# A two-axis transform with twiddle factors, an MLP over pairs of chunks on quarters of TensorE, and a batch norm folded into weights

## Chip, cores, metric

One core of a Trainium2 chip runs one program. The metric is the device time of one execution in microseconds. All arrays are fp32 in HBM.

## The reference, cut to what matters

```python
# x: (32, 48, 56, 56); B images, C = 48 channels, N = 3136 tokens
x = x + window_attention(bn(x)) @ proj            # batch statistics over B and N
h = gelu(conv1x1(bn(x, gamma2, beta2), mlp_w1, mlp_b1))     # 48 -> 192
x = x + conv1x1(h, mlp_w2, mlp_b2)                          # 192 -> 48
t = to_tokens(x)                                  # (32, 3136, 48)
h = relu(bn1(ln(t) @ w1.T))                       # 48 -> 96, running statistics
X = fft(h, axis=1, norm='ortho')                  # over the 3136 tokens
xr = relu(X.real * rd - X.imag * idg + rb)
xi = relu(X.imag * rd + X.real * idg + ib)
y = ifft(xr + 1j * xi, axis=1, norm='ortho').real
t = t + bn2(y @ w2.T)                             # 96 -> 48
t = t + ffn(ln(t))                                # e5m2 products, f16 sums, 48 -> 192 -> 48
```

## The kernel before

Three parts follow one another, each a block of five engine programs. The first takes the batch statistics of x (from L286), the second runs the window attention and writes x_mid to HBM (from L375), the third (from L688) does the rest. Images go in 16 pairs: image b of a pair lies on partitions 64b to 64b+47, channels on partitions, tokens along the free axis in seven chunks of CH = 448.

The third part is a software pipeline of 18 rounds, written out by `rounds` (L755): `body(f, m, t)` works on three pairs at once, the front f, the middle m, one behind it, and the tail t, two behind. 14 of the 18 rounds have all three. The order on each engine is that of the program text; every step has a semaphore (`Step`), and a planner (`bank_of`, `freed`, L715 to L752) gives each tile its PSUM bank in rotation (0 to 5 for front and tail, 6 and 7 for the middle) and names the evacuation that frees it.

A round has four stages in the order of the text:

- **F**: nine steps. For the tail: centre, square, variance, Ln and Exp on ScalarE, then VectorE writes `ffn_in`. For the middle: `dft2`, the gates, `mixer_out`.
- **MLP**: nine steps. For the front pair a chunk a step: `mlp_in` (batch norm on ScalarE, L845), `mlp_up` (two products that use 64 rows each, one over all 128), GELU, `mlp_down` (one full product, two in column halves), `mlp_out` (residual, VectorE). For the tail: `ffn_up`, `ffn_hidden`, `ffn_down`, `ffn_out`, and GpSimd's last add. For the middle: the gates of image 1.
- **A**: nine steps, `layernorm` of the front into `ring` beside the first `idft2` tiles of the middle; the late ones (`Z_LATE`) follow.
- **M**: `mixer_in` and `dft1` of the front, `idft1` of the middle between the tiles of `dft1`.

The transform of 3136 = 64 x 49 tokens is a prime-factor one: index maps modulo 64 and 49 take the place of twiddle factors. Because of them the layer norm is written twice, one period after the other, into `ring` ("two_periods"): VectorE writes the first, GpSimd (L818) and ScalarE (L963) copy it to the second. `mixer_in` reads its stationary operand from it with a stride of 49 elements. On the way back GpSimd clears all of `ring` (L827), ScalarE writes the products of `idft1` into it by a skewed pattern (L979), VectorE adds the first period to `xb` (L1279), GpSimd the second (L832). Since h is real, only K1 = 33 of 64 lines of the first axis are kept; both images make 66. A gate tile holds 5 lines of 49, for each of the two images in turn: 14 tiles. On the gates ScalarE makes two scaled copies (L880) and two relus (L889), VectorE four sums (L1222, L1226) and two joins (L1236).

All matrix products of the third part go through `mm` (L1006); an fp32 product is two pairs of LDWEIGHTS and MATMUL. The output partitions of a product say which columns of the array its stationary operand takes.

## Time and profile before

| | |
|---|---|
| Median of 3 runs | 3314.78 us (3313.95 to 3318.06) |
| The profiled execution: its own time | 3318.35 us |
| its span | 3316.6 us |
| TensorE busy | 2918.0 us |
| ScalarE, VectorE, GpSimd busy | 2211.1, 2150.2, 789.0 us |
| mean granted TensorE clock | 0.978 |

The span is from the first to the last instruction. PE is the matrix product of TensorE, PEld its weight loads, DVE VectorE, ACT ScalarE, POOL GpSimd, SP SyncE. In brackets behind a row of a timeline stands how long the engine was idle before it, and what ended that. A stationary operand of fp32 with R rows and S columns is written R*S.

### The profile page before, as it was taken

To read this page: it belongs to the slowest core of one execution; us is meant where nothing else is said; L and a number is where in the kernel's file an instruction comes from. 1 tells how busy PE (TensorE), PEld (TensorE's weight loads), DVE (VectorE), ACT (ScalarE), POOL (GpSimd) and SP (SyncE) were. 2 spreads that over 40 slices of the span, in tenths; PEclk is the share of its full clock that TensorE was granted. 3 is DMA by queue.
4 is the path that set the end of the run, shared out by engine and by line. 5 is a ranking of instruction groups with operands and counts; after the bars stand their busy time and mean duration, and the time that the engine had idled before them with its cause. 6 is when DMAs were issued, how large, how long until landed. Compare 5 with 4: busy or idle time off the path is not lost.

```text
span 3316.6 us, 118416 instructions
## 1 busy us (share of the span) xinstructions
PE 2918.0 (88%) x48232; PEld 2114.2 (64%) x48232; DVE 2150.2 (65%) x4050; ACT 2211.1 (67%) x4561; POOL 789.0 (24%) x837
## 2 busy tenths in 40 slices
PE   0089999999999789989999899899998999999987
PEld 0067777777777367567576675665756757657574
DVE  3568888888888344664755746647567475584666
ACT  0067777777777555775766757758677577685764
POOL 3022222222222402122221221222212212222123
PEclk9999999999999889999999999999999999999998
DMA  6822222222222100100101001010010010100000
GB/s 118 134 55 65 61 64 65 60 65 65 61 64 64 33 6 12 31 8 25 30 2 31 14 19 30 4 29 20 13 31 12 21 30 2 31 16 17 20 7 25
DMA packets 145984, 121.42 MB, mean 37 GB/s; under 512 B 106016, under 2 KB 139808, under 8 KB 144032
## 3 DMA queue, kind: packets, MB, share of 16 engines
q1 hardware_dynamic: 137504, 98.03, 13.7%
q0 software_dynamic: 8192, 19.28, 1.8%
q8 instruction: 213, 3.49, 0.4%
q14 instruction: 75, 0.61, 0.1%
HBM read 78.70 MB, written 38.54 MB: 35 GB/s over the span
## 4 chain that ended last, share of the span: by engine, by line
PE 34%; ACT 13%; DVE 12%; issue 4%; POOL 3%; DMA 0%; DVEq 0%; ACTq 0%; POOLq 0%; SPq 0%
PE bank L1006 34%; DVE tokens_tail L1279 4%; ACT gate_t L880 3%; ACT var_rstd L865 2%; POOL two_periods L827 2%; ACT gate_u L889 1%; DVE gate_t L1226 1%; DVE gate_u L1222 1%; DVE ffn_hidden L1262 1%; ACT ffn_y L907 1%; DVE ffn_y L1258 1%; ACT two_periods L979 1%; DVE gated L1236 1%; ACT squares L857 1%; ACT mlp_in L845 1%
## 5 line engine op out<-in xcount | busy, mean ns | idle before, releaser
L1006 PEld LDWEIGHTS bank<-constants,dft 113*96 113x96 f32 x2112 | 230.7, 177 | 145.3 <-issue 76.0
L804 POOL TENSOR_TENSOR out_chunk<-tokens_tail,ffn_o 128x448 f32<-128x448 f32 x112 | 116.4, 1039 | 863.2 <-DVE ffn_o L1267 863.2
L1006 PE MATMUL bank<-constants,dft 113*96 113x98 f32 x2112 | 239.1, 263 | 54.7 <-DVE gate_t L1226 43.9
L1320 DVE COPY dft<-bank 128x462 f32<-128x462 f32 x128 | 82.0, 640 | 303.9 <-PE bank L1006 303.9
L620 DVE TENSOR_REDUCE max<-bank 98x16 f32<-98x784 f32 x256 | 248.3, 970 | 43.2 <-PE bank L539 43.2
L623 DVE TENSOR_TENSOR shifted<-bank,max 98x784 f32<-98x784 f32 x256 | 249.9, 976 | 32.8
L880 ACT ACTIVATE gate_t<-bank,weights 96x245 f32<-96x245 f32 (+1 forms) x448 | 218.1, 540 | 78.9 <-PE bank L1006 78.9
L1006 PE MATMUL bank<-mlp_in,weights 64*128 64x448 f32 (+1 forms) x672 | 230.5, 602 | 45.5 <-DVE tokens_front L1251 29.1
L425 POOL TENSOR_TENSOR x_mid_group<-proj_out,x_residual 128x392 f32<-128x392 f32 x128 | 129.6, 1012 | 562.0 <-DVE proj_out L644 558.5
L1006 PEld LDWEIGHTS bank<-constants,mixer_out 98*33 98x33 f32 x6144 | 201.1, 155 | 93.1 <-issue 76.1
L857 ACT ACTIVATE squares<-bank 128x448 f32<-128x448 f32 x224 | 120.3, 537 | 189.2 <-PE bank L1006 189.1
L465 ACT ACTIVATE probsT<-bank 113x392 f32<-113x392 f32 x512 | 229.8, 510 | 17.4 <-PE bank L550 5.3
L539 PEld LDWEIGHTS bank<-k,q 64*98 64x98 f32 x4096 | 204.1, 163 | 43.3 <-issue 43.1
L550 PE MATMUL bank<-constants,shifted 98*128 98x98 f32 x2048 | 228.7, 255 | 1.6 <-DVE shifted L623 1.6
L1006 PE MATMUL bank<-constants,mixer_out 98*33 98x49 f32 x6144 | 215.2, 226 | 15.3 <-DVE idft L1272 8.0
L1006 PEld LDWEIGHTS bank<-wa,gated 96*98 96x98 f32 x2112 | 199.7, 171 | 44.6 <-DVE gate_t L1226 35.3
L1204 DVE SCALAR_TENSOR_TENSOR two_periods<-bank,constants,var_rstd 128x448 f32<-128x448 f32 x112 | 76.6, 684 | 226.7 <-ACT var_rstd L868 226.7
L539 PE MATMUL bank<-k,q 64*98 64x98 f32 x4096 | 221.7, 255 | 2.0 <-ACT k L449 0.8
L1006 PE MATMUL bank<-wa,gated 96*98 96x48 f32 x2112 | 205.3, 253 | 18.0 <-DVE gate_t L1226 17.7
L1006 PE MATMUL bank<-squares,constants 128*128 128x448 f32 x448 | 208.8, 560 | 12.2 <-ACT var_rstd L865 12.1
L851 ACT ACTIVATE mlp_hidden<-bank 128x448 f32<-128x448 f32 x336 | 168.1, 555 | 68.5 <-PE bank L1006 68.3
L1006 PE MATMUL bank<-mlp_hidden,weights 128*64 128x448 f32 (+1 forms) x672 | 205.0, 560 | 0.0
(126 smaller groups left out, 6593.4 us busy)
## 6 DMA issues: line engine op xcount, KB each, us to landing
x_stats_in<-x_dram SPq DMA_DIRECT2D x32, 588.0 KB, 10.3
x_group<-x_dram SPq DMA_DIRECT2D x256, 73.5 KB, 2.6
x_residual<-x_dram SPq DMA_DIRECT2D x256, 73.5 KB, 1.9
x_mid<-x_mid_group POOLq DMA_DIRECT2D x256, 73.5 KB, 2.1
xmid_chunk<-x_mid SPq DMA_DIRECT2D x224, 84.0 KB, 2.1
out_dram<-out_chunk SPq DMA_DIRECT2D x224, 84.0 KB, 1.9
weights<-weights_dram SPq DMA_DIRECT2D x1, 1121.0 KB, 5.3
constants<-constants_dram SPq DMA_DIRECT2D x1, 471.0 KB, 8.4
```

The source lines that it names most:

```text
L425: nc.gpsimd.tensor_tensor(xm[:, o, :], xt[:, o, :], res[:, e, :], ALU.add)\
L465: nc.scalar.activation(pt[PROW, e, r, :, b, :, :].rearrange("p h w t -> p w h t"), T[r][PROW, 0:2 * W4 * WT].rearrange("p (w h t) -> p w h ...
L539: ins = nc.tensor.matmul(psum[0:2 * WT, 2 * b + r, n * 2 * WT:(n + 1) * 2 * WT], q[own, e, b, n, :, :].rearrange("p h t -> p (h t)"), k[ow ...
L550: ins = nc.tensor.transpose(T[r][:, n * 2 * WT:(n + 1) * 2 * WT], p[0:2 * WT, b, r, n, :, :].rearrange("p s t -> p (s t)"), c("ident")[0:2 ...
L620: nc.vector.tensor_reduce(top, src, AX.X, ALU.max).then_inc(mxs.sem, 1)
L623: nc.vector.tensor_tensor(p[0:2 * WT, b, :, :, :, 0:WT].rearrange("p r w s t -> p r (w s) t"), src, top.unsqueeze(3).to_broadcast([2 * WT, ...
L804: nc.gpsimd.tensor_tensor(ob[:, k % 2, :], xb[:, tok], o16[:, k % 2, :], ALU.add)\
L851: nc.scalar.activation(hid[:, k % 2, j, :], bank_of["up", HB * k + j][:, 0:CH], ACT.Gelu)\
L857: nc.scalar.activation(sq[:, n % (LAG + 1), :], bank_of["xc" + ln, n][:, 0:CH], ACT.Square)\
L880: nc.scalar.activation(tr[:, n % TR, j, 0:cnt * N2].rearrange("p (k f) -> p k f", f=N2), xr[:, :, 0, :], ACT.Identity, bias=w(bi, slice(0, ...
L1006: return nc.tensor.matmul(dst, lhs, rhs, start=start, stop=stop)
L1279: nc.vector.scalar_tensor_tensor(xb[:, tok], ring[:, tok], c2o[:, :], xb[:, tok], ALU.add, ALU.add).then_inc(c1_s.sem, 1)
```

## The change

The sizes become NA = 49 and NJ = 64: token n = 64a + j. `dft1` transforms over a for each j and keeps K1 = 25 lines of 49; `dft2` transforms over j with one matrix for each line k1, into which the twiddle factors are multiplied (`f2`, 25 x 128 columns); `idft1` has them in its own matrices (`i2`, 64 x 49). Both tables are a new input of 3.24 MB (128 partitions x 6336 fp32), loaded by SyncE at the head of the third part, ahead of the first x_mid chunks.

- The layer norm of the front is written by one VectorE instruction for each chunk into `ln[p, j, a]`; the ring, its copies, its clearing and the skewed writes go. `mixer_in` has 64 x 2 products of 96 moving columns instead of 49 x 2, with 49 stationary columns that lie side by side.
- `dft1`: 96 x 2 products, 64 stationary and 50 moving columns (was 49 and 66). `dft2`: 50 products of 128 moving columns (was 66 of 98). `mixer_out`: 50 x 2 of 64 stationary columns (was 66 of 98). `idft2`: 48 x 4 of 25 adjacent stationary and 64 moving columns, each in its quarter of the columns (was 48 x 4 of 33 strided, and 49, in halves). `idft1`: 64 x 2 of 49 moving columns, on 64 rows and 64 columns each, image 0 of one tile beside image 1 of the tile before it (was 49 x 2 of 64, 97 rows).
- Gate tiles hold 4 lines of 64: 13 tiles, 7 in stage F, 6 in stage MLP. Six `idft2` tiles of 8 channels, all beside the layer norm; none is late.
- VectorE adds each `idft1` tile to `xb` straight from PSUM (`residual`), in M between its `dft1` copies; ScalarE and GpSimd have no part in it.
- `w1` is multiplied by the batch norm's scale and its bias row filled on the chip, once (`fold`). `mlp_in` goes; `mlp_up` reads the x_mid chunk, of which GpSimd sets the bias row to one once.
- `mlp_up` and `mlp_down` treat hidden lines 128 to 191 of two chunks together, as four products of 64 rows by 64 columns; chunk 6 stays alone. Down projections are issued for chunks 0 and 1, 2 and 3, 4 and 5, 6 at steps 3, 5, 7, 8. Eight hidden slots form a ring.
- Weights that are only needed for preparing lie in a buffer of the first part, with a DMA of their own.

```diff
-H_T = [(s, min(5, N2 - s)) for s in range(0, N2, 5)]
-A_T = [(s, min(7, MH - s)) for s in range(0, MH, 7)]
-X_T = [(s, min(5, K1 - s)) for s in range(0, K1, 5)]
-Z_T = [(s, min(10, C - s)) for s in range(0, C, 10)]
+H_T = tiles_of(NJ, 5)
+A_T = tiles_of(MH, 10)
+X_T = tiles_of(NQ, 4)
+T_T = tiles_of(NQ, 8)
+Z_T = tiles_of(C, 8)
+Y_T = tiles_of(NJ, 10)
...
+                sp.dma_start(f2[:, :, :].rearrange("p k j -> p (k j)"), twiddles[:, 0:TW_F2]).then_inc(s_tw, 16)
...
 def gelu(f, k):
-                    for j in range(HB):
-                        act.wait_ge(up_ps.sem, up_ps.done(f, HB * k + j))
+                    for u in hidden_of(k):
+                        act.wait_ge(up_ps.sem, up_ps.done(f, u))
+                        if HB * NCH * f + u >= HR:
+                            rnd, v = divmod(HB * NCH * f + u - HR, HB * NCH)
+                            act.wait_ge(dn_ps.sem, dn_ps.done(rnd, min(2 * (v // 6) + 1, NCH - 1)))
...
 def mlp_up(f, k):
+                    elif k % 2:
+                        for half in range(2):
+                            for b in range(2):
+                                own = slice(64 * b, 64 * b + 64)
+                                ins = mm(bank_of["up", here[2 + b]][64 * half:64 * half + 64, 0:CH],
+                                         w("w1", own)[:, 128 + 64 * b:192 + 64 * b],
+                                         xmi[own, (k - 1 + half) % XR, :])
...
 def mlp_down(f, n):
+                    for b in range(2):
+                        for half in range(2):
+                            own = slice(64 * half, 64 * half + 64)
+                            ins = mm(bank_of["down", chunks[half]][64 * b:64 * b + 64, 0:CH],
+                                     w("w2", own)[:, 64 + 64 * half:128 + 64 * half],
+                                     hid[own, hid_slot(f, hidden_of(chunks[1])[2 + b]), :], False, True)
...
 def mixer_in(f, n):
-                            ins = mm(bank_of["h", n][64 * b:64 * b + N1, r * MH:(r + 1) * MH],
-                                     ring[:, at:at + N2 * (N1 - 1) + 1:N2], wa1[:, b, :])
+                            ins = mm(bank_of["h", n][64 * b:64 * b + NA, r * MH:(r + 1) * MH], ln[:, s + r, :],
+                                     wa1[:, b, :])
...
 def idft2(m, n):
+                        for b in range(2):
+                            for ri in range(2):
+                                at = 64 * b + 32 * ri
+                                ins = mm(bank_of["z", n][at:at + K1, r * NJ:(r + 1) * NJ],
+                                         tm[:, s + r, K1 * b:K1 * b + K1], c("i1")[:, ri * NJ:(ri + 1) * NJ])
...
 def idft1(m, n):
+                            if 0 <= n - b < NY and r < Y_T[n - b][1]:
+                                own = slice(64 * b, 64 * b + 64)
+                                ins = mm(bank_of["y", n - b][64 * b:64 * b + C, r * NA:(r + 1) * NA],
+                                         z[own, Y_T[n - b][0] + r, :], i2[own, Y_T[n - b][0] + r, :])
...
                     if f is not None:
-                        pe.wait_ge(dup_s.sem, dup_s.done(f))
-                        pe.wait_ge(dup2_s.sem, dup2_s.done(f))
+                        pe.wait_ge(ln_s["A"].sem, ln_s["A"].done(f))
...
                 pe.wait_ge(s_psum, len(bank))
+                pe.wait_ge(s_fold, 3)
+                mm(bank[0][:, 0:256], fold[:, :], w("w1")).then_inc(s_fold, 1)
+                pe.wait_ge(s_tw, 32)
+                pe.wait_ge(s_fold, 5)
                 rounds(pe, body)
...
+                def residual(m, n):
+                    s, cnt = Y_T[n]
+                    tok = xb[:, :].rearrange("p (a j) -> p a j", j=NJ)[:, :, s:s + cnt]
+                    dve.wait_ge(y_ps.sem, y_ps.done(m, n))
+                    nc.vector.scalar_tensor_tensor(
+                        tok, bank_of["y", n][:, 0:cnt * NA].rearrange("p (j a) -> p a j", a=NA), c2o[:, :], tok,
+                        ALU.add, ALU.add).then_inc(c2_s.sem, 1)
```

## Rows read from the trace of the kernel before

**Rows 1.** The page: the span, and the busy time of each engine
```profile
span 3316.6 us, 118416 instructions
PE 2918.0 (88%) x48232; PEld 2114.2 (64%) x48232; DVE 2150.2 (65%) x4050; ACT 2211.1 (67%) x4561; POOL 789.0 (24%) x837
```
**Rows 2.** Busy time by stretch: length, PE, PEld, DVE, ACT, POOL, clock, DMA, GB/s
```profile
1843.19:1870.19 27.00, 23.59 (x135) 16.34 (x135) 21.43 (x49) 21.37 (x48) 6.53 (x5) 0.87 0.00 1
1870.19:1919.45 49.26, 45.54 (x259) 23.64 (x259) 39.43 (x100) 42.53 (x94) 11.13 (x14) 1.00 0.11 31
1919.45:1947.47 28.02, 27.07 (x440) 19.35 (x438) 11.17 (x19) 13.73 (x25) 2.80 (x5) 1.00 0.13 36
1947.47:1977.95 30.48, 28.13 (x783) 27.85 (x780) 9.89 (x14) 16.10 (x23) 8.76 (x4) 1.00 0.02 3
1306.56:3181.30 1874.74, 1726.87 (x22484) 1206.68 (x22485) 1146.64 (x2508) 1311.82 (x2646) 409.19 (x379) 0.99 0.07 19
```
**Rows 3.** Timeline of TensorE, end of F and two steps of MLP: start us, us
```profile
1866.85 1.67 PE L1006 MATMUL bank<-squares,constants 128*128 128x448 f32 x4
...
1896.48 1.85 PE L1006 MATMUL bank<-wa,gated 96*98 96x48 f32 x20
1898.17 0.73 PE L1006 MATMUL bank<-ffn_hidden,fw_e5m 128*128 128x448 fp8e5 x3
1898.74 1.82 PE L1006 MATMUL bank<-mlp_hidden,weights 128*128 128x448 f32 x6
1900.49 0.74 PE L1006 MATMUL bank<-ffn_in,fw_e5m 128*128 128x448 fp8e5 x3
1901.16 1.97 PE L1006 MATMUL bank<-mlp_in,weights 64*128 64x448 f32 x6
1902.97 1.01 PE L1006 MATMUL bank<-constants,dft 113*96 113x98 f32 x10
```
**Rows 4.** Timeline of TensorE, stages A and M of the same round
```profile
1940.28 1.43 PE L1006 MATMUL bank<-constants,mixer_out 98*33 98x49 f32 x40
1941.64 1.77 PE L1006 MATMUL bank<-squares,constants 128*128 128x448 f32 x4
...
1947.47 11.27 PE L1006 MATMUL bank<-wa,two_periods 128*64 128x96 f32 x195
...
1965.36 0.99 PE L1006 MATMUL bank<-constants,idft 97*48 97x64 f32 x28 [1.72 <-ACT two_periods L979]
...
1971.76 0.95 PE L1006 MATMUL bank<-constants,idft 97*48 97x64 f32 x28
1972.54 4.77 PE L1006 MATMUL bank<-constants,mixer_in 128*49 128x66 f32 x160
```
**Rows 5.** Groups by form: busy us, mean ns of one; idle before them (attention, 128 window groups)
```profile
L523 PE MATMUL bank<-weights,xn_group 128*49 128x48 f32 x4096 | 121.4, 212 | 0.0
L514 PE MATMUL bank<-xn_group,weights 64*64 64x196 f32 x2048 | 115.9, 342 | 13.6 <-DVE xn_group L630 13.6
L572 PE MATMUL bank<-probsT,v 113*32 113x49 f32 x8192 | 114.7, 207 | 0.0
```
**Rows 6.** Groups by form: the batch norm of the MLP on ScalarE
```profile
L845 ACT ACTIVATE mlp_in<-xmid_chunk,bn_bias,bn_scale 128x448 f32<-128x448 f32 x112 | 86.6, 773 | 17.3 <-DMA xmid_chunk<-x_mid 17.2
```
**Rows 7.** Timeline of TensorE, first round, mixer_in
```profile
1159.34 12.24 PE L1006 MATMUL bank<-wa,two_periods 128*64 128x96 f32 x196 [3.15 <-ACT two_periods L963]
```
**Rows 8.** Timelines of VectorE and TensorE, from M into F
```profile
1838.98 8.65 DVE L1279 SCALAR_TENSOR_TENSOR tokens_tail<-two_periods,bn_offset_col,tokens_tail 128x448 f32<-128x448 f32 x7 [1.13 <-ACT two_periods L979]
...
1849.21 1.95 PE L1006 MATMUL bank<-constants,dft 113*96 113x98 f32 x10 [2.56 <-DVE gate_t L1226]
```
**Rows 9.** The first loads of the run (columns of rows 2), and TensorE's first product
```profile
8.00:10.00 2.00, 0.00 (x0) 0.00 (x0) 0.00 (x0) 0.00 (x0) 0.00 (x0) 1.00 0.95 391
...
1112.43 3.66 PE L1006 MATMUL bank<-mlp_in,weights 64*128 64x448 f32 x6 [7.84 <-ACT mlp_in L845]
```
**Rows 10.** Timeline of weight loads, first round, the column halves of a down projection
```profile
1132.49 0.20 PEld L1006 LDWEIGHTS bank<-mlp_hidden,weights 128*64 128x64 f32 x4 [0.65 <-issue]
```

More of the change, by code:

```diff
@@ L83 @@
 W_AT, W_N = offsets(W_COLS)
+P_AT, P_N = offsets(P_COLS)
 C_AT, C_N = offsets(C_COLS)
@@ L924, in body @@
                         if m is not None:
-                            for k in T_AFTER.get(n + 1, ()) if n + 1 < NX else ():
+                            for k in T_AFTER[n + 1] if n + 1 < X1 else ():
                                 mixer_out(m, k)
-                        if f is not None and n in (3, 4):
-                            mlp_in(f, n - 3)
                     if t is not None:
@@ L936, in body @@
                             gelu(f, n - 1)
-                        if m is not None and n < NX:
-                            gates(m, NX + n)
-                            for k in T_AFTER.get(NX + n, ()):
+                        if m is not None and X1 + n < NX:
+                            gates(m, X1 + n)
+                            for k in T_AFTER[X1 + n]:
                                 mixer_out(m, k)
@@ new lines, in mlp_down @@
+                def mlp_down(f, n):
+                    chunks = downs(n)
+                    for k in chunks:
+                        free("down", k)
+                    pe.wait_ge(gel.sem, gel.done(f, hidden_of(chunks[-1])[-1]))
+                    for k in chunks:
+                        for b in range(2):
+                            mm(bank_of["down", k][64 * b:64 * b + 64, 0:CH], w("w2")[:, 0:64],
+                               hid[:, hid_slot(f, hidden_of(k)[b]), :], True, False)
+                    if len(chunks) == 1:
+                        k = chunks[0]
+                        mm(bank_of["down", k][:, 0:CH], w("w2")[:, 64:192], hid[:, hid_slot(f, hidden_of(k)[2]), :],
+                           False, True).then_inc(dn_ps.sem, 1)
+                        return
+                    for b in range(2):
+                        for half in range(2):
[3 more added lines that the diff above has]
+                                     hid[own, hid_slot(f, hidden_of(chunks[1])[2 + b]), :], False, True)
+                            if b:
+                                ins.then_inc(dn_ps.sem, 1)
@@ L1152, in body @@
                             mlp_up(f, n - 1)
-                        if m is not None and n < NX:
-                            dft2(m, NX + n)
-                            for k in T_AFTER.get(NX + n, ()):
+                        if m is not None and X1 + n < NX:
+                            dft2(m, X1 + n)
+                            for k in T_AFTER[X1 + n]:
                                 mixer_out(m, k)
@@ L1187, in body @@
                             dft1(f, n)
-                        if m is not None and 3 <= n <= len(Y_T):
-                            idft1(m, n - 1)
+                        if m is not None and n + 2 <= NY:
+                            idft1(m, n + 2)
                     if f is not None:
```

430 lines of the change are left out of this document (204 added, 226 removed).

## The prediction

> **What bounds the kernel now.** I read three views in this order: the page for the span, the busy time by stage, and the timelines of TensorE. The span is 3316.6 us and TensorE is busy for 88% of it [rows 1]. From 1306.56 on come 14 like rounds, 1874.74 us in all, 133.9 us each [rows 2]: whatever the change does to one such round counts 14 times. The statistics and the window attention ahead of them are not touched. One round of 134.76 us splits into four stages [rows 2]: F (layer norm of the tail pair beside the first gates of the middle pair), MLP, A (layer norm of the front pair beside idft2), and M (mixer_in, dft1, idft1). The reader is to see that TensorE is busy for 45.5 of 49.3 us, 27.1 of 28.0 and 28.1 of 30.5 in the last three: it sets them. In F it shows 23.6 of 27.0 at a granted clock of 0.87, and VectorE and ScalarE 21.4 each, so there it is the chain from one gate tile to the next. But in MLP ScalarE has 42.5 and VectorE 39.4 us: taking more than that off TensorE is worth nothing while they stay.
>
> What an instruction of TensorE costs is the distance between starts, and the last of a group shows 0.17 us more (idft1: 0.95 us, next start after 0.78) [rows 4]. A full pass of 448 columns costs 0.37 us among its like and 0.44 where forms alternate; the six instructions of a down projection, two full passes and two pairs, cost 1.75 us [rows 3]. A mixer_out instruction (98 stationary, 48 moving columns) costs 85 to 87 ns, dft2 (98 moving) 84 [rows 3], idft2 34, mixer_in 57, dft1 29, idft1 28 [rows 4].
>
> **The change, part by part, for one round.**
>
> MLP. Six groups of two passes replace eight for each of three pairs of chunks, since the last 64 hidden lines of two chunks run as four quarters at once. Does this hold? The q/k projection has just this pattern, 16 instructions of 64x64 with 196 columns, 0.163 us of columns each at full clock: 115.9/128 = 0.91 us a group, against 2.6 us in turn [rows 5]. So four run together. -6 x 0.88 = -5.3 us. mixer_out goes from 66 instructions of 87 ns to 96 of half the width in two column groups. The nearest row is the v projection (49 stationary, 48 moving): 121.4/128 = 0.95 us for 32, so 24 to 30 ns each [rows 5]; I take 28, and 5.8 becomes 2.7. dft2 has 66 x 85 ns, then 44 x 111 (85 x 128/98): 5.6 becomes 4.9. TensorE's 45.5 falls to 36.4. ScalarE loses five mlp_in of 0.77 us [rows 6], 0.67 between starts, and one gate tile in 14 (1.5 us): 42.5 to 37.6. VectorE loses that tile, 2.2 us: 37.2. So three engines stand level, and the stage can't end before 37.6. It had 3.7 us without TensorE when one engine was clearly ahead; to that comes 1.2 us, mostly because the GELU of the last chunk waits for the down projections of chunks 4 and 5 to free its slot. I take 42.5, bounds 38.5 and 47.3.
>
> A. idft2 goes from 384 instructions in two column groups (12.7 us) to 384 in four. Attention's value product is that form, 64 instructions of 32 x 49 in four groups: 114.7/128 = 0.90 us with its tail [rows 5]. With 64 columns, (0.90 - 0.17) x 64/49 = 0.95 us for a tile of 64, and 6.0 for six with changes of form: -6.7. The late mixer_out, 26 x 87 ns, becomes 40 x 28: -1.2. But before, three late idft2 tiles hid the last layer norm, and now nothing is left there: mixer_in waits for Ln, Exp and VectorE after the last variance. In the first round, which has no idft2, that wait is 3.15 us [rows 7], with a copy and its hand-off (0.75) in it that go; +2.4. Stage: 28.0 - 6.7 - 1.2 + 2.4 = 22.5.
>
> M. mixer_in: 256 instructions for 195, but the stationary columns now lie side by side. At 57 ns the old ones are dearer than 96 moving columns in two groups (40): I hold the stride of 49 responsible. At 42 it is 10.8 against 11.1: -0.3 (bounds 10.2 and 14.8). dft1: 384 with 50 moving and 64 stationary columns at 28 ns, 10.8 against 11.1: -0.3. idft1: 256 instructions, in pairs of quarters at 23.5 ns, the first tile alone at 43: 6.6 against 5.5, +1.1. VectorE adds y to xb straight from PSUM between its dft copies; ScalarE's y copies, the clearing of their buffer and the 1.72 us that TensorE waits for them [rows 4] are gone: -1.7. Some 13 changes between 128-row and quarter tiling, +1.0. And the wait ahead of it costs clock: in the first round mixer_in takes 12.24 us after its wait against 11.27 [rows 4, 7], so 1.0 lost; an instruction of 42 ns loses more by running at 80 than one of 57 does: 1.0 x 0.47/0.29 = +1.6. Stage: 30.5 + 1.4 = 31.9, say 32.0.
>
> F. VectorE ends 8.65 us of residual at 1847.6, and only then sums the gates; dft2 waits 2.56 us for that, and its ten instructions take 1.95 us at the low clock [rows 8]. After the change the residual is done inside M and the gates start some 2.3 us earlier. -2.3, and -1.3 for two mlp_in, +0.6 for tiles of 256 for 245: 24.0 (bounds 22 and 26). GpSimd's adds, copies and clearing lay beside other work and are worth nothing in themselves.
>
> Round: 24.0 + 42.5 + 22.5 + 32.0 = 121.0, so -13.8, 14 times: -193. The round with no tail gains the MLP, A and M terms, -9; the one with no front F, A and one gate tile, -11; the last no longer follows GpSimd's seven adds, -6. The first saves 5.3 in its MLP, but now waits at its head for 3.24 MB of twiddles, queued ahead of the x_mid chunks: at the 391 GB/s of the first loads 8.3 us, at two thirds of it 12.5, from about 1107.5, against the first product at 1112.43 [rows 9]; the fold (four small steps) and the preset of xmi lie under that. +7, net +1 with the dearer M. Sum: 3316.6 - 193 - 25 = 3098.6 us of span. The profiled execution's own time, 3318.35, is 1.8 above its span, and the median of the runs 3.6 below that: **3097 us**.
>
> **Rivals.** A: MLP doesn't shrink by the sum. ScalarE and VectorE, 37.6 and 37.2, feed each other in order, and the pairs make the work lumpy; the stage ends at 47.3. For it: it would idle 9.7 us, and three level engines are the case in which such chains show. +4.8 x 14: 3164 us. B: it closes up to 39 and the 2.4 us wait costs no clock: -5.1 x 14, 3025 us. C: the change doesn't do what it says, quarters go in turn: six sets x (4 x 0.75 - 0.85) = +12.9 on TensorE, MLP at 53: +10.8 x 15: 3259 us. Against it stand the q/k rows.
>
> D: every change of tiling costs the whole 0.17 us by which a group's duration exceeds the distance, because nothing of the next overlaps it. Some 16 changes more than now, of which 1.0 us is in the sum: +1.8 x 15, 3124 us. For it: passes cost 0.44 instead of 0.37 where forms alternate; against it: that is 0.07, not 0.17. The Trainium skill (TensorEngine Tiling (Array Packing), Key Properties) says that changing the tiling mode drains TensorE. By that rule D's time comes out.
>
> E, on the other side: stationary loads of 64 columns go one at a time though their column groups differ. mixer_in shows just that rate now, 57 ns. It decides in dft1 and mixer_out, 584 instructions a round: at 55 ns +15.8 a round, +221, and +32 in the other rounds: **3350 us**, slower. From 51 ns on nothing of the gain is left. Against it: four loads of 64 columns of the down projection take 0.20 us together [rows 10], about half of four in turn; and dft1 runs at 29 with 49 columns. The Trainium skill (TensorE: Matmul & The Clock Gate, LDWEIGHTS (loading the stationary operand)) gives a load its columns / 1.2 ns, an estimated 53 ns for 64; by it, with loads in turn, the sum would be E's.
>
> **Numbers.** Forecast 0.46, A 0.22, B 0.17, C 0.05, D 0.06, E 0.04. 3020 to 3180 holds the forecast, A, D and B. Two tenths of a per cent is about what a measurement here can tell. Faster by more than it: 0.96; within it: 0.01; slower: 0.03.
>
> **What would show it.** Rounds of about 121 us; MLP near 42 with the three engines busy 36 to 38; idft2 tiles of 0.95 us; dft1 near 28 ns; a wait of about 2.4 us ahead of mixer_in and a low clock in it; VectorE free at the head of F. Wrong would be: quarters not together, dft1 over 40 ns, or MLP over 47 us.

## The result, and the profile after

The changed kernel takes **3193.52 us** (median of 4 runs, 3189.45 to 3205.06) against 3314.36 for the kernel before: ratio 0.9641, 95% interval 0.9614 to 0.9669. The direction was forecast, the size was not: the forecast was 3097, and 3193.5 lies 13.5 us above the top of the range. The profiled execution took 3189.45 us, its span is 3187.8.

Read the 14 like rounds first, then one round by stage. Columns: stretch, its length, busy time (instructions) of TensorE, weight loads, VectorE, ScalarE and GpSimd, granted clock, DMA share, GB/s. The first line is all 14 rounds, the second the first round's MLP (which has no other stream beside it); the next four are F, MLP, A and M of one of them; the last is an MLP stage of another round.

```profile
1297.94:3065.03 1767.09, 1557.78 (x25004) 1020.01 (x25005) 1048.44 (x2338) 1117.89 (x2366) 157.97 (x196) 0.98 0.08 21
1112.11:1145.15 33.04, 24.76 (x109) 6.79 (x109) 4.51 (x7) 12.81 (x23) 3.37 (x7) 0.80 0.10 28
1928.50:1950.58 22.08, 20.06 (x148) 12.78 (x149) 17.76 (x45) 20.04 (x46) 0.00 (x0) 1.00 0.00 1
1950.58:2000.43 49.85, 40.98 (x323) 18.75 (x322) 37.51 (x97) 36.95 (x84) 11.28 (x14) 0.97 0.10 28
2000.43:2022.65 22.22, 18.74 (x421) 10.52 (x421) 10.86 (x15) 12.69 (x23) 0.00 (x0) 1.00 0.18 50
2022.65:2055.36 32.71, 32.16 (x896) 31.21 (x897) 8.78 (x13) 10.18 (x17) 0.00 (x0) 0.95 0.02 4
...
1825.31:1873.57 48.26, 39.41 (x323) 18.12 (x322) 37.51 (x97) 36.93 (x84) 11.28 (x14) 1.00 0.10 28
```

A round is 1767.09/14 = 126.2 us, against 133.9 before [rows 2]. Means of the 14, taken from the first start of each stage in TensorE's timeline: F 22.1, MLP 49.3, A 22.2, M 32.6. Here A begins at the first product of its layer norm. The forecast and [rows 2] end MLP one group of products earlier, at the first product of A's program, which is `idft2` before (its row reads `mixer_out`) and a late tile of `mixer_out` after (its row reads `gated`). Both places in both kernels, the kernel before first:

```profile
1919.45 1.36 PE L1006 MATMUL bank<-constants,mixer_out 98*33 98x49 f32 x40
1920.74 1.02 PE L1006 MATMUL bank<-tokens_front,constants 128*128 128x448 f32 x2
```
```profile
1998.90 1.14 PE L991 MATMUL bank<-wa,gated 96*64 96x48 f32 x32
2000.43 0.99 PE L991 MATMUL bank<-tokens_front,constants 128*128 128x448 f32 x2 [0.39 <-DVE tokens_front L1272]
```

With the forecast's boundary the means are F 22.1, MLP 47.8, A 23.7, M 32.6, against 24.0, 42.5, 22.5, 32.0 forecast. So the reader is to see one stage that failed. MLP fell by 1.5 us (from 49.3 with this boundary; with the other, from 50.6 to 49.3) where 6.8 were forecast, though in a stage at full clock (1825.31 to 1872.04) ScalarE fell to 36.8 us and VectorE to 36.7, as reckoned (37.6 and 37.2). TensorE fell from 45.5 to 38.3, less than reckoned (36.4). The stage lengths from here to the end of the experiments have the boundary at A's layer norm.

What TensorE waits for in that stage, from its timeline (start us, us, work, and in brackets the idle time before it and its releaser):

```profile
1957.05 1.14 PE L991 MATMUL bank<-wa,gated 96*64 96x48 f32 x32 [1.35 <-DVE gate_t L1247]
...
1961.72 0.98 PE L991 MATMUL bank<-xmid_chunk,weights 64*64 64x448 f32 x8 [1.34 <-ACT ffn_y L912]
...
1968.93 2.64 PE L991 MATMUL bank<-mlp_hidden,weights 128*64 128x448 f32 x16
1971.50 0.74 PE L991 MATMUL bank<-ffn_in,fw_e5m 128*128 128x448 fp8e5 x3
1974.46 3.05 PE L991 MATMUL bank<-xmid_chunk,weights 64*128 64x448 f32 x12 [2.22 <-DVE tokens_front L1272]
1977.44 1.59 PE L991 MATMUL bank<-forward_twiddles,dft 128*96 128x128 f32 x8
...
1988.57 1.94 PE L991 MATMUL bank<-xmid_chunk,weights 64*128 64x448 f32 x12 [1.69 <-DVE tokens_front L1272]
...
1997.05 1.92 PE L991 MATMUL bank<-mlp_hidden,weights 128*64 128x448 f32 x6 [0.84 <-ACT mlp_hidden L856]
```

The down projection of chunks 0 and 1 is done at 1971.5. The next up projection needs its bank, which VectorE frees with the residual (L1272). VectorE's own timeline says when it gets there:

```profile
1971.16 0.47 DVE L1243 SCALAR_TENSOR_TENSOR gate_u<-bank,weights,gate_t 96x256 f32<-96x256 f32 x1
...
1973.40 0.33 DVE L1288 TENSOR_SCALAR ffn_o<-ffn_o,fb 128x448 f16<-128x448 f16 x1
1973.64 1.27 DVE L1272 SCALAR_TENSOR_TENSOR tokens_front<-bank,weights,xmid_chunk 128x448 f32<-128x448 f32 x2
...
1980.12 0.48 DVE L1243 SCALAR_TENSOR_TENSOR gate_u<-bank,weights,gate_t 96x256 f32<-96x256 f32 x1 [2.81 <-ACT gate_t L885]
```

It comes to the residual behind a whole gate tile, 2.1 us after the down projection's end. TensorE then runs the up projection (1974.46) and only behind it dft2 (1977.44); ScalarE makes `gate_t` of that, and VectorE, which had made TensorE wait, now waits 2.81 us itself. That is a loop of orders: no engine is full, and each idles once.

The clock takes part too. In this round TensorE starts at about half of full clock (1.2 of 2.4 GHz) after the 2.71 us wait ahead of mixer_in (first two lines) and after the 2.22 us wait (last line):

```profile
2019.90:2022.65 2.75, 0.04 (x2) 0.01 (x1) 2.17 (x3) 1.67 (x3) 0.00 (x0) 1.00 0.00 0
2022.65:2026.00 3.35, 3.35 (x44) 3.35 (x46) 0.00 (x0) 0.66 (x1) 0.00 (x0) 0.53 0.03 5
...
1974.40:1978.00 3.60, 3.54 (x15) 1.19 (x16) 2.59 (x7) 1.42 (x3) 1.04 (x2) 0.59 0.51 142
```

It costs an MLP stage 1.6 us (49.85 against 48.26 above, the one at granted clock 0.97, the other at 1.00). It does not follow every such wait: five of the 14 MLP stages run at 1.00, and the one shown has waits of 2.22 and 1.69 us in the same places.

### The profile page after: what moved, and what is told of

It reads as the page before. It is cut to its first block, busy times and chain, and to the rows that moved or that the text cites. A ratio compares the mean times of both kernels' runs of the same rounds, so it can differ in the third digit from the quotient of the medians.

```text
span 3187.8 us, 123533 instructions
## 1 busy us (share of the span) xinstructions
PE 2714.2 (85%) x51114; PEld 1894.8 (59%) x51114; DVE 2046.0 (64%) x3862; ACT 1989.9 (62%) x4241; POOL 490.7 (15%) x626
## 4 chain that ended last, share of the span: by engine, by line
PE 34%; DVE 17%; ACT 9%; issue 5%; POOL 1%; DVEq 0%; POOLq 0%; ACTq 0%
PE bank L991 34%; DVE gate_t L1247 3%; DVE ffn_hidden L1283 3%; ACT gate_t L885 3%; DVE gate_u L1243 2%; DVE gated L1257 2%; DVE ffn_y L1279 2%; ACT var_rstd L870 2%; ACT gate_u L894 1%; DVE tokens_front L1272 1%; ACT squares L862 1%; DVE ffn_o L1288 1%; ACT var_rstd L873 1%; ACT ffn_y L912 1%; DVE mixer_tokens L1223 1%
## 5 line engine op out<-in xcount | busy, mean ns | idle before, releaser
L991 PEld LDWEIGHTS bank<-forward_twiddles,dft 128*96 128x96 f32 x1600 | 191.9, 168 | 140.0 <-issue 78.9
L991 PE MATMUL bank<-xmid_chunk,weights 64*128 64x448 f32 (+2 forms) x864 | 190.5, 632 | 83.2 <-DVE tokens_front L1272 58.6
L991 PE MATMUL bank<-forward_twiddles,dft 128*96 128x128 f32 x1600 | 225.2, 285 | 31.5 <-DVE gate_t L1247 22.6
L885 ACT ACTIVATE gate_t<-bank,weights 96x256 f32<-96x256 f32 (+1 forms) x416 | 209.6, 563 | 45.4 <-PE bank L991 44.7
L1301 DVE SCALAR_TENSOR_TENSOR tokens_tail<-bank,bn_offset_col,tokens_tail 128x490 f32<-128x490 f32 (+1 forms) x112 | 76.5, 683 | 247.2 <-PE bank L991 247.1
L991 PE MATMUL bank<-wa,mixer_tokens 128*49 128x96 f32 x4096 | 197.4, 265 | 43.5 <-DVE mixer_tokens L1223 43.5
L991 PEld LDWEIGHTS bank<-wa,mixer_tokens 128*49 128x49 f32 x4096 | 194.1, 137 | 55.1 <-DVE mixer_tokens L1223 55.1
L1243 DVE SCALAR_TENSOR_TENSOR gate_u<-bank,weights,gate_t 96x256 f32<-96x256 f32 (+1 forms) x208 | 97.1, 467 | 165.5 <-ACT gate_t L885 165.4
L991 PE MATMUL bank<-constants,mixer_in 113*64 113x50 f32 x6144 | 201.2, 223 | 0.7 <-ACT mixer_in L963 0.7
L555 PEld LDWEIGHTS bank<-constants,shifted 98*128 98x128 f32 x2048 | 180.8, 141 | 21.4 <-DVE shifted L628 2.6
```

The source lines that it names most:

```text
L555: ins = nc.tensor.transpose(T[r][:, n * 2 * WT:(n + 1) * 2 * WT], p[0:2 * WT, b, r, n, :, :].rearrange("p s t -> p (s t)"), c("ident")[0:2 ...
L885: nc.scalar.activation(tr[:, n % TR, j, 0:cnt * NJ].rearrange("p (k f) -> p k f", f=NJ), xr[:, :, 0, :], ACT.Identity, bias=w(bi, slice(0, ...
L991: return nc.tensor.matmul(dst, lhs, rhs, start=start, stop=stop)
L1243: nc.vector.scalar_tensor_tensor(tile(ur, j), xi, col, tile(tr, j), ALU.mult, ALU.add)\
```

## The experiments

Two theories at first. **V:** VectorE has no slack, so what stands behind it is late. **P:** the pairs cost what they save (two down projections at once, a ring of eight hidden tiles, ScalarE's order). The runs forced a third, **O**, the loop of orders told above. Each kernel is the changed one with the edit shown, unless it says otherwise; each edit's time is given with its ratio to the kernel before (the changed kernel's is 0.9641).

**1. Chunk by chunk.**
```
-                return range(3 * k, 3 * k + 2) if k % 2 == 0 else range(3 * k - 1, 3 * k + 3)
+                return range(3 * k, 3 * k + 3)
...
-                return [n - 3, n - 2] if n % 2 and n > 2 else []
+                return [n - 2] if n > 1 else []
```
`mlp_up` and `mlp_down` treat each chunk as in the kernel before, and the ring has six hidden tiles instead of eight.

> The changed kernel with the channel MLP chunk by chunk again (eight full passes for two chunks instead of six), the new transform and the folded weights kept. Theory P (the pairing itself: lumps, the rotation of banks, the ring of eight hidden tiles, ScalarE's order) says that the MLP stage gets shorter without the pairs although TensorE has 5.3 us more to do in it: 44 to 46 us instead of 48.3, about 3140 to 3170 us, and the MLP of the first full round returns from 33.0 to about 31. Theory V (VectorE has no slack in the stage, and what stands behind it is late, paired or not) says that the stage stays at 47.5 to 49, 3185 to 3205 us. Theory S (TensorE's saving was real and came through) says 3193.5 + 14 x 5.3, about 3265 us.

Measured: 3162.43 us, 0.9537 (0.9521 to 0.9553), so 31 us faster without the pairs. MLP stages of 48.07, all alike and at full clock:

```profile
1945.90:1993.98 48.08, 43.50 (x300) 21.06 (x298) 38.20 (x97) 37.63 (x84) 11.17 (x14) 1.00 0.11 30
```

TensorE is busy 4.1 us longer (43.5 for 39.4) in a stage no longer than before. M is 31.06 in ten rounds of 14 and 32.7 in four: the rest of the gain is clock. TensorE waits the same 2.71 us ahead of mixer_in in all 14. The first line is of a round of the ten, the second of one of the four:

```profile
1892.73 10.77 PE L987 MATMUL bank<-wa,mixer_tokens 128*49 128x96 f32 x256 [2.71 <-DVE mixer_tokens L1193]
2016.19 12.42 PE L987 MATMUL bank<-wa,mixer_tokens 128*49 128x96 f32 x256 [2.71 <-DVE mixer_tokens L1193]
```

Theory S (the saving came through) is out. The 44 to 46 of theory P did not come either.

**2. Nine hidden tiles.**
```
-HR = 8
+HR = 9
```


> The changed kernel with nine hidden tiles in the ring instead of eight, so that the last GELU waits for an older down projection. Theory P says that this one wait (3.23 us of ScalarE at the end of the stage, with the evacuation of the FFN's last product behind it) is on the path: 1.5 to 3 us a round, 3150 to 3172 us. Theory V says that VectorE comes to its last steps late for other reasons, and gives 0 to 0.7 us a round: 3183 to 3194 us.

3161.29 us, 0.9538 (0.9522 to 0.9554). MLP 48.3, M 31.8 on average. The last GELU's 3.23 us wait was on the path, but half of what it returned came as clock in M. The waits of 2.22 to 2.57 and 1.69 us for the residuals stay.

**3. The residual early** (VectorE's step).
```
+                        if t is not None and 0 < n < NCH:
+                            ffn_hidden(t, n)
                         if f is not None and n <= NCH:
-                            for k in downs(n - 1):
+                            for k in downs(n):
                                 mlp_out(f, k)
-                        if t is not None and 0 < n < NCH:
-                            ffn_hidden(t, n)
```


> The changed kernel with VectorE's order changed in one place: the residual of a pair of chunks stands behind the FFN's hidden tiles of the same step, ahead of the gate sums, no longer at the head of the next step. Theory V says that the 2.22 and 1.69 us that TensorE waits for that residual in the middle of the stage are its loss: both waits fall to under 0.5, the MLP stage from 48.3 to 45 to 46.5, 3150 to 3175 us. Theory P says that VectorE then stands and waits for the down projection of the pair and everything behind it is later: within 1 us a round, 3180 to 3207 us.

3194.27 us, 0.9644 (0.9628 to 0.9660): nothing. The timeline of TensorE shows why:

```profile
1971.83 1.94 PE L991 MATMUL bank<-xmid_chunk,weights 64*128 64x448 f32 x12 [0.21 <-DVE tokens_front L1272]
...
1979.57 1.27 PE L991 MATMUL bank<-wa,gated 96*64 96x48 f32 x32 [1.87 <-DVE gate_t L1247]
```

The two waits for the residual fall to 0.21 us, as theory V asked, and 1.87 us for `gate_t` takes their place. The lateness was handed to the next thing in VectorE's order. Theory V in its first form, that these waits were the loss, fell here.

**4. A lighter VectorE, first try.**
```
-  nc.vector.tensor_scalar(y16[:, j, :], y16[:, j, :], fb1[:, j:j + 1], 0.0, ALU.add, ALU.max)
+  nc.vector.tensor_scalar(y16[:, j, 0:8], y16[:, j, 0:8], fb1[:, j:j + 1], 0.0, ALU.add, ALU.max)
```


> The changed kernel with the FFN's bias and ReLU on 8 of the 448 columns of each hidden tile; the rest of the bias and the ReLU is left out of the output. It takes some 0.35 to 0.6 us each off 21 instructions of VectorE in the MLP stage, 8 to 11 of its 37.5 us. Theory V says that the stage follows VectorE until ScalarE's 37 us and its waits stop it: 43 to 45 us, 3115 to 3150 us. Theory P says that the pairs and ScalarE's order still hold it: 47 to 48.3, 3175 to 3194 us.

3185.44 us, 0.9608 (0.9592 to 0.9624). The probe was too weak: an instruction of 8 columns still takes 0.22 us where 448 take 0.33, so VectorE lost 1.8 us (35.7 for 37.5 in the stage) and not 8. It decides nothing.

**5. The gate tile first** (TensorE; ScalarE's order likewise, gates and mixer_out ahead of the GELU).
```
+                        if m is not None and X1 + n < NX:
+                            dft2(m, X1 + n)
+                            for k in T_AFTER[X1 + n]:
+                                mixer_out(m, k)
                         if f is not None and 0 < n <= NCH:
                             mlp_up(f, n - 1)
-                        if m is not None and X1 + n < NX:
-                            dft2(m, X1 + n)
-                            for k in T_AFTER[X1 + n]:
-                                mixer_out(m, k)
```


> The changed kernel with the gate tile of each step (dft2, mixer_out on TensorE, their gate instructions on ScalarE) ahead of the channel MLP's up projection and GELU in each engine's order, no longer behind them. Theory O (a loop of orders: the up projection waits for the residual of a pair, VectorE comes to that residual behind its gate sums, those wait for dft2, and dft2 stands behind the up projection) says that the wait for the residual then costs the gates nothing: the MLP stage from 48.3 to 44 to 46.5, 3140 to 3170 us. Theory V (VectorE's own work fills the stage) says that the order changes nothing: 3185 to 3200 us.

3153.92 us, 0.9524 (0.9508 to 0.9540), 40 us faster. MLP 47.3 on average, M 32.2. The waits for the residuals are 0.39 and 0.74 us; a new one of 2.48 us stands at the head of the stage, where nothing is left to hide the first gate tile:

```profile
1945.57 1.63 PE L991 MATMUL bank<-wa,gated 96*64 96x48 f32 x32 [2.48 <-DVE gate_t L1247]
...
1963.10 1.94 PE L991 MATMUL bank<-xmid_chunk,weights 64*128 64x448 f32 x12 [0.39 <-DVE tokens_front L1272]
```

The same instructions in another order, and the waits of the loop fall: that is theory O's sign. The total is inside its range, the stage (44 to 46.5 expected) is not; the rest of the 40 us came from M's clock and the other rounds.

**6. Two idft2 tiles late.**
```
-BESIDE_LN = ... + [[("z", n)] for n in range(NZ)] + [[]]
+BESIDE_LN = ... + [[("z", n)] for n in range(4)] + [[]] * 3
+Z_LATE = range(4, NZ)
```
TensorE and VectorE do `Z_LATE` behind the last variance product and the last layer norm.

> The changed kernel with the last two of six idft2 tiles moved behind the last variance product, so that they lie in TensorE's wait for the last layer norm (2.71 us). If that wait is empty time and A goes by TensorE, A plus wait falls by 1.6 to 2.1 us a round, and mixer_in begins with a busier TensorE, so that it may also keep its full clock (another 1.0 to 1.7 us): 14 to 15 times 1.6 to 3.7, 3138 to 3170 us. If instead the chain of each layer norm (square, variance, Ln, Exp, product) sets A, the two tiles only leave holes where they stood: 3185 to 3197 us.

3142.98 us, 0.9485 (0.9469 to 0.9500), 50 us faster. A and M of one round, and mixer_in in TensorE's timeline:

```profile
1985.30:2005.64 20.34, 18.45 (x421) 10.54 (x421) 9.81 (x14) 12.47 (x23) 0.00 (x0) 1.00 0.19 55
2005.64:2036.70 31.06, 30.51 (x897) 29.56 (x897) 9.91 (x15) 10.19 (x17) 0.00 (x0) 1.00 0.02 4
```
```profile
2005.64 10.77 PE L993 MATMUL bank<-wa,mixer_tokens 128*49 128x96 f32 x256 [0.99 <-DVE mixer_tokens L1228]
```

A gives 1.9 us and M 1.6, in every round: with 0.99 us of idle time ahead of it instead of 2.71, mixer_in keeps the upper clock and takes 10.77 us instead of 12.42. The wait cost nearly as much clock as time here; in the ten rounds of run 1 it cost none.

**7. A lighter VectorE, in earnest.**
```
+                    wide = NJ if n < X1 else 8
-                    xi = ...[:, :, 1, :]
+                    xi = ...[:, :, 1, 0:wide]
```
and the same cut in `tile`, with the edit of run 4.

> The changed kernel with a lighter VectorE in the MLP stage alone: the four gate sums of each of the last six tiles on 8 of their 64 columns a row, and the FFN's bias and ReLU on 8 of 448 columns of each hidden tile; the rest of both is left out of the output. It takes 6 to 9 us off VectorE's 37.5. Theory V says that the stage gets shorter by most of that: 42 to 45 us, 3100 to 3150 us. Theory O or P (orders, or the pairs, with VectorE no more than one party to them) says 46 to 48.3, 3160 to 3195 us.

3134.45 us, 0.9467 (0.9451 to 0.9483), 59 us faster. VectorE has 30.9 us in the stage instead of 37.5, and the stage is 45.8 on average: 3.5 us for 6.6.

```profile
1932.63:1978.50 45.87, 40.96 (x323) 19.12 (x322) 30.94 (x97) 37.16 (x84) 11.38 (x14) 0.96 0.11 31
```

The total lies in theory V's range and the stage between the two. So VectorE is a party to it: half of the time taken off it comes through, though it idles for 15 us of the stage.

**8. The stride back** (mixer_in's read and the layer norm's write go by the same layout).
```
-            ln = sb("mixer_tokens", [128, NJ, NA], at=part)
+            ln = sb("mixer_tokens", [128, NA, NJ], at=part)
```


> The changed kernel with the layer norm's tokens stored as rows of 64 again, so that mixer_in's stationary columns lie 64 floats apart and no longer side by side; all else as changed. If the stride is what made an instruction of mixer_in 57 ns before and 47 after, it goes back to 55 to 59: 256 x 10 ns, +2.5 us in each of 16 rounds, 3225 to 3245 us. If it was something else (the 96 moving columns, the loads of 49 columns), nothing changes or VectorE's plain store gains a little: 3185 to 3197 us.

3248.29 us, 0.9810 (0.9793 to 0.9826): +55 us. M is 35.9 instead of 32.6 and mixer_in takes 15.38 us in the timeline, instead of 12.42, with a wait of much the same length (2.44 us) ahead of both:

```profile
2049.87 15.38 PE L991 MATMUL bank<-wa,mixer_tokens 128*49 128x96 f32 x250 [2.44 <-DVE mixer_tokens L1223]
```

The expectation was +2.5 us a round; it is +3.3, and the MLP stage fell to the lower clock in all 14 rounds (49.8 on average). The stride is the reason.

**9. All three**: nine slots, gate tile first, late idft2.

> The changed kernel with three edits together: nine hidden tiles, the gate tile ahead of the channel MLP in each engine's order, and two idft2 tiles behind the last variance product. Alone they gave about -32, -40 and -50 us against the changed kernel. A part of each came from the same place (a clock that stays at its upper level in mixer_in). If the MLP stage adds up (nine slots -1.4, order -2.1 a round) and A and M keep 20.3 and 31.1: 22.1 + 46 + 20.3 + 31.1 = 119.5 a round against 126.2, some 3095 us (3080 to 3115). If the order of gates and the ninth slot cure the same wait, only one of them counts: 3105 to 3125 us.

**3090.34 us**, 0.9318 (0.9305 to 0.9331): 3.2% faster than the changed kernel and the fastest one with the whole computation (run 12 is level with it). All 14 rounds, then MLP, A and M of one:

```profile
1920.69:1966.26 45.57, 40.33 (x323) 18.94 (x321) 37.64 (x97) 37.07 (x84) 11.28 (x14) 0.96 0.12 32
1966.26:1986.63 20.37, 18.48 (x425) 10.55 (x421) 9.66 (x13) 12.47 (x23) 0.00 (x0) 1.00 0.20 53
1986.63:2017.69 31.06, 30.50 (x897) 29.56 (x897) 9.91 (x15) 10.18 (x17) 0.00 (x0) 1.00 0.02 4
1299.61:2973.44 1673.83, 1533.90 (x25005) 1009.42 (x25005) 1052.17 (x2338) 1117.29 (x2366) 157.81 (x196) 0.98 0.08 22
```

A round is 119.6 us: 22.1, 46.05, 20.35, 31.06. The stage terms add up, as the first case expected.

**10. The same, chunk by chunk** (edits of 5, 6 and 1).

> The kernel of e9 with the channel MLP chunk by chunk (six hidden tiles, eight full passes for two chunks). TensorE has about 4 us more a round in the MLP stage. Theory P (the pair's lumps cost what its passes save) says that it stays level with e9 or ahead of it: within 10 us. Theory O (the saving was real and was lost in the loop of orders) says that with the loop gone the pairs are worth 1.5 to 4 us a round: e10 20 to 55 us slower than e9.

3139.80 us, 0.9464 (0.9447 to 0.9481): 49 us slower than with the pairs. Where run 1 said that the pairs lose 31 us, this says that they gain 49. The order is not all of that swing; runs 13 and 14 divide it.

**11. All three with the lighter VectorE** (edits of 9 and 7).

> The kernel of e9 with the lighter VectorE of e7 in the MLP stage (gate sums of the last six tiles on 8 of 64 columns a row, the FFN's bias and ReLU on 8 of 448 columns of a hidden tile; the rest of both left out of the output): 6.6 us off VectorE. Without the loop of orders, if VectorE is then what the stage goes by, it falls by 3 us or more, 40 or more us under e9; if ScalarE's 37 us and TensorE's 40 do, by under 1.5 us a round, 0 to 20 us under e9.

3035.66 us, 0.9155 (0.9142 to 0.9167), 55 us under run 9. MLP is 42.58 in every round, at full clock; VectorE has 31.5 us in it and ScalarE 36.8. So with the loop gone the stage follows what VectorE does, as the first case said. Not all of the 3.5 us is waiting: TensorE's own work is 1.5 us shorter at granted clock 1.00 (38.84) than at 0.96 in run 9 (40.33):

```profile
1898.64:1941.23 42.59, 38.84 (x324) 18.22 (x322) 31.45 (x97) 36.76 (x84) 11.89 (x14) 1.00 0.12 34
```

**12. All three with another head.** ScalarE makes the scaled identity of the fold, and GpSimd presets two of the six x_mid buffers first.
```
-                nc.vector.tensor_scalar(fold[:, :], c("ident"), bn_scale[1][:, :], None, ALU.mult)
+                nc.scalar.activation(fold[:, :], c("ident"), ACT.Copy, scale=bn_scale[1][:, :])
...
+                for n, some in enumerate((slice(0, 2), slice(2, XR))):
```


> The kernel of e9 with the head of the third part mended: the scaled identity of the fold made by ScalarE, not by VectorE beside GpSimd, and GpSimd's preset of the x_mid buffers in two pieces, so that the first loads start after the first. If the head's 6.8 us more than before are the fold (5.23 us on VectorE) and the preset (7.07 us on GpSimd) and not the twiddle load, the time from the x_mid statistics to the first product falls from 20.1 us by 3 to 5.5; if it is the 3.24 MB of twiddles, whose load begins at the same time, by under 1 us. The total then lies 0 to 6 us under e9's, which is at the edge of what the times can tell.

3092.60 us, 0.9323 (0.9308 to 0.9338), level with run 9. From the x_mid statistics to the first product it is 19.3 us (1095.31 to 1114.59) instead of 20.1. The fold is done 5 us sooner, and TensorE then waits for the twiddles:

```profile
1107.98 1.19 PE L999 MATMUL bank<-weights,bn_fold 128*128 128x256 f32 x2 [7.18 <-DVE bn_fold L1367]
1114.59 1.87 PE L999 MATMUL bank<-xmid_chunk,weights 64*128 64x448 f32 x4 [5.42 <-DMA inverse_twiddles<-twiddles_dram]
```

The 3 to 5.5 us expected of the fold did not come (0.8 did): fold and twiddles lie side by side, and each alone holds the head.

Still open was how the MLP term's excess divides, and what the pairs are worth.

**13. Chunk by chunk, late idft2, the old order** (edits of 1 and 6).

> The kernel of e10 (channel MLP chunk by chunk, two idft2 tiles late) with the gate tile behind the up projection again, as in the changed kernel. e10 was 49 us slower than e9; this tells what of it is the pairs and what the new order costs a kernel without pairs. If the order suits the chunks no better than the pairs, this one is slower than e10: 3140 to 3170 us, and all of the 49 is the pairs. If the order harms the chunks (the MLP stage of e1 was 48.1, that of e10 49.0), it is 10 to 20 us faster than e10: 3120 to 3130 us, and the pairs at their best are worth 30 to 40 us against the chunks at theirs.

3130.46 us, 0.9447 (0.9429 to 0.9465): 9 us faster than run 10, just under the 10 to 20 of the second case (MLP 48.3 against 48.9). The new order harms the chunks slightly. It is also 12.5 us faster than run 6, which has the pairs in the same order with the same late tiles: there the pairs still lose. Each at its better order, the pairs are worth 3130.5 - 3090.3 = 40 us; but the pairs then have nine hidden tiles and the chunks six, and no run gives the chunks more.

**14. Run 9 with eight slots.**

> The kernel of e9 without its ninth hidden tile. If the ninth slot still counts beside the new order (the last GELU's wait of 3.23 us goes, and the last two residuals come earlier), this one is slower than e9 by 0.7 to 1.4 us a round: 3100 to 3112 us. If both cure the same wait, it is level with e9: 3086 to 3098 us.

3114.21 us, 0.9392 (0.9374 to 0.9409): 24 us slower than run 9. MLP is 47.55 against 46.05. The ninth slot is worth 1.5 us a round beside the new order, a little over what was expected. So the pairs (ring of eight) against the chunks (ring of six) are worth -31 us in the changed kernel (run 1), -12.5 with the late idft2 tiles (runs 6 and 13), and +26 with the new order as well (runs 14 and 10); the ninth slot makes it +49. The order turns the sign, and accounts for 38 of the 80 us between the ends.

**15. The kernel before with the gate tile first.**

> The kernel before, with only the gate tile ahead of the up projection and GELU. If the loop of orders is the pairs' own (two residuals at once, two steps apart), the kernel before gains nothing: within 15 us of it, on either side. If the kernel before had the loop too, it gains as the changed kernel did, 25 to 40 us: about 3275 to 3290 us.

3347.08 us, 1.0099 (1.0080 to 1.0117): 31 us slower, twice the bound given. Its TensorE waits 2.45 us for the first gate tile at the head of MLP, and the mixer_out behind it (20 instructions in 3.57 us, 1.85 in [rows 3]) runs at the lower clock:

```profile
1333.84 3.57 PE L1006 MATMUL bank<-wa,gated 96*98 96x48 f32 x20 [2.45 <-DVE gate_t L1226]
```

So of these two orders the old one suits the chunks, here and in run 13, and the change, by pairing them, made it the wrong one.

## Why the prediction missed

**The failed step is the MLP term of the sum**, "I take 42.5, bounds 38.5 and 47.3": with the forecast's own boundary between MLP and A it measured 47.8, above even its upper bound, 5.3 us a round too much, 74 us over 14 rounds. What ScalarE and VectorE would have to do was right there. TensorE's 36.4 us was not: it measured 38.3 at full clock. Of that the pairs gave 4.1 us (run 1) where 5.3 were reckoned. But TensorE idles over 8 us in the stage, so its busy time is not what the stage is long by. What was wrong was the allowance for idle time, a constant taken from a stage in which one engine was clearly ahead. Rival A named the mechanism (level engines that feed each other in order, lumpy pairs), with a chance of 0.22, and its 47.3 was only 0.5 short.

The runs divide the excess. Order and ring together take 2.8 us off the stage so bounded (47.8 to 45.0, run 9), the order alone 2.0 (run 5), the ninth slot alone 0.5 (run 2), which takes another 0.4 off A. The lighter VectorE takes off 3.5 us more: 45.0 to 41.5 (run 11), 1.0 under the forecast, but with 6.2 us less of VectorE than the kernel has. The lower clock, 1.0 us of the 47.8 (46.7 where the clock stays at 1.00), is within these numbers. What remains open is which of VectorE's waits or lengths makes up its 3.5 us: the lighter instructions shorten both its load and the latency of each gate tile, and no run here tells these two apart.

**The baseline** was off too. "-13.8, 14 times" was counted from a round of 134.76 us, while the mean of the 14 is 133.9 [rows 2]: 0.85 x 14 = 12 us too much gain. The 0.85 us lie in F, whose 27.00 us at granted clock 0.87 was taken for the rule. F had 26.1 on average, and 24.9 in the two rounds in which the clock stayed up:

```profile
2379.54:2404.42 24.88, 21.10 (x135) 13.96 (x135) 21.34 (x49) 21.20 (x48) 6.53 (x5) 1.00 0.00 1
```

**F** (24.0 forecast, 22.1 measured) came out 1.9 us better, and this is the clock. The first gate sum comes 2.2 us earlier (1930.67 in a stage from 1928.50, against 1847.56 in one from 1843.19), as said (2.3). From full clock to full clock F falls by 2.8 us, where 3.0 were forecast; that the products behind the wait would also return to the upper clock was not in the sum.

**A** (22.5, 23.7) was 1.2 us too cheap. Its layer norm waits 0.39 us for the last residual, and idft2's first tile 0.77 us for ScalarE. Idft2 tiles take 1.02 us from start to start, forecast 0.95 and their change of form apart, and the uncovered wait was 2.71 us of idle time, forecast +2.4. **M** (32.0, 32.6) held nearly. In run 6, mixer_in at full clock has the next start 10.70 us on, 41.8 ns each (42 forecast; now its reason is shown, run 8); the lower clock costs 1.6 us (1.6 forecast). Dft1 and idft1 with their changes of tiling take 19.6 us (2035.00 to 2054.6), where 10.8 + 6.6 + 1.0 = 18.4 were in the sum: 40 instructions of dft1 take 1.30 to 1.31 us beside idft1, some 32.5 ns each, forecast 28, and idft1 in pairs of quarters takes 25.8, forecast 23.5.

**The head**: "+7" for twiddles; it is 20.1 us from the statistics (1092.0) to the first product (1112.11), against 13.3 before (1099.1 to 1112.43, [rows 9]): +6.8. But "the fold and the preset of xmi lie under that" was wrong, so that the size agrees is partly luck. In the changed kernel the fold held it (TensorE idles 12.45 us for `bn_fold`), with the twiddles close behind (run 12). That the first product came at the same moment in both profiles is only because the work ahead of it, which the change does not touch, ended 7 us sooner in the profile of after. Over all the profiles its last step, the statistics, starts anywhere from 1091.1 (run 3) to 1099.7 us (run 10), so this is scatter.

The sum of it, on profiled spans: 3187.8 - 3098.6 = 89.2 us; rounds 14 x (5.3 + 1.2 + 0.6 - 1.9) = 73, the baseline 12, the other four rounds 11, less the 7 us of the work ahead. The median lies another 7 us off, since 3193.5 is 5.7 above the span where 1.6 below was reckoned. Of the other rounds, the first one's MLP stands out: 30.9 before, 25.6 forecast, 33.0 measured at a granted clock of 0.80, with TensorE busy for 24.8. There VectorE has only the residuals to do (4.5 us), so its load is not what idles TensorE. Without the pairs that stage takes 31.0 to 31.2 (runs 1, 10, 13). Whether the ring does it is not settled: with nine slots it takes 30.2 us in run 2 and 32.4 in run 9.

**Rivals.** B needed MLP at 39: no. C (quarters in turn) is out: eight quarter products of the up projection take 0.98 us. D (0.17 us for each change of tiling): dft1 alone runs at about 30 ns an instruction, and at 32.5 where idft1 comes between:

```profile
2048.61 1.37 PE L991 MATMUL bank<-constants,mixer_in 113*64 113x50 f32 x40
2049.92 0.56 PE L991 MATMUL bank<-inverse_twiddles,idft 64*48 64x49 f32 x8
2050.40 4.41 PE L991 MATMUL bank<-constants,mixer_in 113*64 113x50 f32 x144
```

So a group of dft1 is about 0.1 us longer for it (40 x 2.5 ns). What share the idft1 groups bear is not measured, so D is neither shown nor excluded by this; all of dft1 and idft1 together came 1.2 us over the sum. The Trainium skill (TensorEngine Tiling (Array Packing), Key Properties) says that a change of mode drains TensorE; the 0.1 us here agrees with that and does not prove it. E (64-column loads in turn, from 51 ns on nothing gained) is out: dft1, with 64 stationary columns, runs at 30 to 32.5 ns. The Trainium skill (TensorE: Matmul & The Clock Gate, LDWEIGHTS (loading the stationary operand)) gives an estimated 53 ns for such a load (64 / 1.2); the measured distance between instructions is well under it, so at that price loads for different column groups can't be made in turn. At that price, too, the four loads in 0.20 us of [rows 10] are about what four in turn would take, and not "about half": that row was no evidence against E.

The range failed because its top, 3180, lay only 16 us above rival A's 3164 and left no room for other errors beside A. MLP passed A's end by 0.5 us a round (6 us), the baseline, A and M added 12, 17 and 9, the ends of the kernel 4 and the median 7, and F took off 27.

## What to carry to other kernels

When a change takes work off the one engine that is ahead and leaves three level ones, trace the orders before trusting the sum: for each wait, what stands ahead of the releasing instruction on its engine, and whether that in turn waits for something behind the waiting one. When work is paired or lumped, the order that suited the single pieces must be chosen again with it: here the same pairs were worth -31 us in the old order and +40 with the order, the ring and the late idft2 tiles that suit them. Waits of TensorE like those of 2.2 to 2.7 us here can cost twice, once as time and once as clock behind them, so work that can fill such a wait is the first to move. And look at the granted clock of the round from which a baseline is taken: F had 24.9, about 26 or 27.0 us with the same work.

## What the runs showed of the hardware that was not expected

- After 2.2 to 2.7 us without products TensorE ran at a granted clock of 0.53 and 0.59 in the stretches shown above (mixer_in 12.42 us instead of 10.77), but not always: after the same 2.71 us mixer_in took 10.77 us in ten of 14 rounds of run 1. After 0.99 us it stayed at the upper level in all 14 rounds of run 6.
- The distance between the stationary columns in SBUF matters: side by side 41.8 ns an instruction in run 6; 64 floats apart 15.38 us instead of 12.42 for the stage's mixer_in at a mixed clock (run 8).
- VectorE is slower where GpSimd works beside it. A cast of 128x448 takes 0.39 us alone and 1.04 beside GpSimd's addition (first two lines). The fold's scaled identity took 5.23 us and ended together with GpSimd's preset of 7.07, where ScalarE makes it in 0.40; that it is GpSimd there too is inferred from the times:

```profile
1968.13 1.06 POOL L831 TENSOR_TENSOR out_chunk<-tokens_tail,ffn_o 128x448 f32<-128x448 f32 x1 [3.93 <-DVE ffn_o L1288]
```
```profile
1968.40 1.04 DVE L1283 CAST ffn_hidden<-ffn_y 128x448 fp8e5<-128x448 f16 x1
```

```profile
1102.32 7.07 POOL L845 TENSOR_SCALAR xmid_chunk<-xmid_chunk,constants 128x2688 f32<-128x2688 f32 x1
```
```profile
1104.24 5.23 DVE L1351 TENSOR_SCALAR bn_fold<-constants,bn_scale 128x128 f32<-128x128 f32 x1
```
```profile
1103.16 0.40 ACT L979 ACTIVATE bn_fold<-constants,bn_scale 128x128 f32<-128x128 f32 x1 [12.63 <-PEq L381]
```
The first four are rows of the changed kernel, the last is of run 12.
